# Attention between two feed-forward blocks: the first unit's row maxima from fp32 scores in SBUF, and a new order of steps

**Trace summary.** One profiled execution on the slowest core, in us unless ns is written; L12 is line 12 of the kernel. 1 busy time (PEld: TensorE's weight loads), 2 busy tenths in 40 slices (PEclk: granted clock), 3 DMA queues, 4 the chain that ended last, 5 costly groups with the idle time before them and its releaser, 6 DMA issues.

```text
span 242.9 us, 4986 instructions; the slowest of 8 cores (240.0 to 242.9 us)
## 1 busy us (share of the span) xinstructions
PE 220.4 (91%) x1783; PEld 116.5 (48%) x1783; DVE 178.4 (73%) x599; ACT 133.2 (55%) x303; POOL 68.5 (28%) x135
## 2 busy tenths in 40 slices
PE   6676999797978999989999999999999989789995
PEld 2326867553433434333344434444444555377672
DVE  5997786376837899999998895998700077886943
ACT  3630476223340055728867876876899963205931
POOL 4883460032580123230022023014104450105000
PEclk9997999999976799999999999999999999999999
DMA  4864000000346334114010001000000000000000
GB/s 103 256 189 154 1 1 3 0 0 0 134 119 199 103 99 102 50 33 119 0 25 28 3 3 53 0 0 5 1 7 0 3 0 3 0 0 4 1 3 22
DMA packets 6774, 11.08 MB, mean 46 GB/s; under 512 B 2172, under 2 KB 4572, under 8 KB 6493
## 3 DMA queue, kind: packets, MB, share of 16 engines
q1 hardware_dynamic: 6749, 10.76, 14.8%
HBM read 8.86 MB, written 1.70 MB: 43 GB/s over the span
## 4 chain that ended last, share of the span: by engine, by line
PE 65%; DVE 14%; ACT 8%; issue 4%; DMA 4%; POOL 3%; SPq 2%; DVEq 0%
PE psum L1063 44%; PE psum L1376 14%; ACT shared L946 4%; DVE parts_cmp L652 3%; DVE slots_t L672 2%; ACT shared L1025 2%; DMA q<-qk_parts 2%; PE psum L1386 1%; DMA xa<-in_x 1%; DVE hidden L858 1%; DVE stats L623 1%; PE psum L1151 1%; DMA qk_parts<-parts_cmp 1%; DVE scr L637 1%; POOL rstd L511 1%
## 5 line engine op out<-in xcount | busy, mean ns | idle before, releaser
L858 DVE CUSTOM_DVE_ANT_0 hidden<-psum,diagmask 128x128 bf16<-128x128 f32 (+7 forms) x128 | 89.3, 754 | 12.5 <-PE psum L1063 12.0
L1025 ACT ACTIVATE shared<-psum 128x512 f32<-128x512 f32 x144 | 79.0, 604 | 22.3 <-PE psum L1063 20.6
L1063 PE MATMUL psum<-k,q 72*128 72x512 bf16 (+1 forms) x192 | 50.6, 338 | 3.4 <-DMA q<-qk_parts 2.5
L1063 PE MATMUL psum<-q,k 75*128 75x512 bf16 (+2 forms) x192 | 50.1, 328 | 0.3
L1063 PE MATMUL psum<-ones 128*128 128x512 bf16 x123 | 38.7, 425 | 2.1 <-DVE ones L786 2.1
L1376 PE MATMUL psum<-shared,v 128*32 128x256 f32 (+1 forms) x640 | 39.8, 364 | 0.2 <-POOL shared L583 0.2
L583 POOL TENSOR_SCALAR_AFFINE_SELECT shared<-shared 128x512 f32<-128x512 f32 x32 | 19.8, 635 | 38.9 <-ACT shared L1025 38.7
L1063 PEld LDWEIGHTS psum<-q,k 75*128 75x128 bf16 x192 | 16.4, 97 | 25.9 <-ACT shared L1025 14.1
L1063 PEld LDWEIGHTS psum<-k,q 72*128 72x128 bf16 x192 | 16.4, 100 | 25.6 <-DVE mx L858 13.0
L1376 PEld LDWEIGHTS psum<-shared,v 128*32 128x32 f32 x640 | 15.9, 109 | 16.5 <-issue 9.8
L1063 PEld LDWEIGHTS psum<-ones 128*128 128x128 bf16 x123 | 12.4, 108 | 13.4 <-issue 5.4
(11 more groups left out here) (198 smaller groups left out, 311.9 us busy)
## 6 DMA issues: line engine op xcount, KB each, us to landing
k<-qk_parts SPq DMA_DIRECT2D x24, 96.0 KB
q<-qk_parts SPq DMA_DIRECT2D x24, 96.0 KB
qk_parts<-parts_cmp SPq DMA_DIRECT2D x12, 128.0 KB, 2.4
masks<-in_masks SPq DMA_DIRECT2D x1, 1024.0 KB, 8.2
rope_c<-in_rope SPq DMA_DIRECT2D x1, 1024.0 KB
xa<-in_x SPq DMA_DIRECT2D x2, 256.0 KB, 3.5
fw<-in_fw SPq DMA_DIRECT2D x2, 256.0 KB, 6.0
fwo<-in_fwo SPq DMA_DIRECT2D x1, 256.0 KB, 5.7
```

What stands on the lines that cost most here:

```text
L858: V.tensor_tensor_reduce(out=junk_v[:, x % 3, 0:n], in0=psum[:, first_bank:first_bank + (n + 511) // 512].rearrange("p a c -> p (a c)")[:, ...
L1025: A.activation(p_buf[:, e % CHUNKS_KEPT, n * m:n * m + n, 0:512 // n], bank(BANK_OF["st", e, m][0]).rearrange("p (j q) -> p j q", j=n), AC ...
L1063: return M.matmul(out, w, m, start=start, stop=stop)
```

**Timings so far.**

| | before |
|---|---|
| time, median of 3 (lowest, highest) | 244.95 us (244.75, 245.39) |
| the profiled execution's own time | 244.62 us |
| span of its slowest core, in the profile | 242.9 us |
| spans of all cores | 240.0 to 242.9 us |
| granted TensorE clock of the cores, mean | 0.970 to 0.979 |
| PE busy | 220.4 us (91%) |
| DVE busy | 178.4 us (73%) |
| ACT busy | 133.2 us (55%) |
| POOL busy | 68.5 us (28%) |
| chain that ended last, by engine | PE 65%, DVE 14%, ACT 8%, issue 4%, DMA 4%, POOL 3%, SPq 2% |

**Task.**

```python
x = x + 0.5 * _L0_ffn_ref(_layernorm(x), ...)      # chosen tokens: attention and gelu block
# _L0_attn_ref, on _layernorm(x):
q = q * cos + rotate_half(q) * sin
k = k * cos + rotate_half(k) * sin
scores = jnp.einsum('bhqd,bhkd->bhqk', q, k) / jnp.sqrt(hd)
scores = jnp.where(causal, scores, -jnp.inf)
attn = jax.nn.softmax(scores, axis=-1)
out = jnp.einsum('bhqk,bhkd->bhqd', attn, v)
x = x + (out.transpose(0, 2, 1, 3).reshape(B, T, D) @ Wo.T + bo)
x = x + 0.5 * _L0_ffn_ref(_layernorm(x), ...)
```

**Patch.**

- The first unit's tiles no longer read the bf16 parts that come back from DRAM. Queries and keys of the first half are multiplied in fp32 straight from the rotated rows in SBUF. The rows are laid out anew (head within the group first, then dimension, then group), so that head j of all four groups lies in rows 32j to 32j+31; the queries of the other groups are set to zero by a scale per row, and the four heads of the first group run in four row tiles of 32 rows. The exponents' scores still come from the bf16 parts.
- VectorE takes these 16 maxima right behind the first half's rotation, with the keys' remainder and low parts between them.
- The second half is projected behind the values; ScalarE brings it out of PSUM with the bias, GpSimd multiplies with cosine and sine and adds, and its parts are stored later.
- The loads are reordered (second unit, first unit, third unit), the third unit is now one of the first half, and the step order is remade with 112 tiles instead of 128.

```diff
@@ -44,10 +44,8 @@
 
 
 
-UNITS = [(0, 0), (0, 1), (1, 0), (1, 1), (1, 2), (1, 3), (0, 2), (0, 3)]
-FIRST_LONG = UNITS.index((1, 0))
-
-AHEAD = 3
+UNITS = [(0, 0), (0, 1), (0, 2), (1, 0), (1, 1), (1, 2), (1, 3), (0, 3)]
+BASE_AFTER = (8, 14)
 LAST_OF = [max(u for u, (h, _) in enumerate(UNITS) if h == n) for n in range(2)]
...
+def block_and_head(u, a):
+
+    return divmod(a, HG) if u == 0 else (a % HB, a // HB)
+
+
+def turn_in(h, which):
+
+    return 2 * h + (1 - which if h else which) + 1
...
 STEPS = (
-    "ttttttwtwttwtwtwttwtwtwttwtwtwtxtwtwtmwttwtwtwttwtwtwststswstxstksstpmststkstpkptsstptsstwstksstpptstspkttsptx"
-    "ktmtptptztsstsstsspststspststspststspststsppxststszkmtsstppststksppkststsppststsppststspststszststsppsxtstspst"
-    "stmpkststsppssppkssttkspppststszststsppststspststtsppxtststttsttspststtppkmsttsttstttspxsktstttpkststttsttsppt"
-    "ststpsxsszssppmsssspppmssssppssssskpppskssssskpppsksssppssszkssskTpppksssJssszpkppknppz")
+    "wwwwwwwwwwwxmwwttttttwtwttwtwtwstswsttstswtksttspsxtspksttmtwtkppttttptttststssstxkststsstsktmpkttptpssttsstpt"
+    "ktsptztstssptskptxstpktmptpttzzssttsssstspststsppssttspststsppstxstsppmststksspststskpsktstsppststspststsppsts"
+    "tszststsppstsxtspssttmpkpssttspssttksppkststsppssttsppssttspssttsspsttspxtststttsttsppmsttstttkszststppkssxpps"
+    "kssspppssszssppmssssppssssppssssppsksssppsksssskpppsksszspTpkJssppkpnz")
 BANKS = (
     "01010101010101010101010101010101010101010101010101010101010101010101010101010101010101010101010101010101010101"
-    "012301230123012301230123012301230123012301")
+    "010102310231023102310231023102310231023102")
...
+        rows_of_unit0, q_of_unit0 = sb("rows_of_unit0", [128, 1]), sb("q_of_unit0", [128, TH])
...
+        rq_late, rt_late = (q_set[:, g, 1].rearrange("p j t -> p (j t)").bitcast(f32).rearrange("p (w t) -> p w t", w=2) for g in (3, 2))
+
+        def rotated(which, h):
+            return rq_late[:, which] if h else rq[:, which, 0:TH]
+
+        def rest(which, h):
+            return rt_late[:, which] if h else rt[:, which, 0:TH]
...
-            for h in range(2):
+            def store_half(h):
                 for p in range(PARTS):
-                    for which in range(2):
+                    for which in ((0, 1), (1, 0))[h]:
                         store_part(h, which, p)
+
+            def half_stored(h):
                 for which in range(2):
                     sp.wait_ge(stored_parts[which][h], 16 * PARTS)
-                for u in (range(FIRST_LONG), range(FIRST_LONG, AHEAD))[h]:
-                    load_unit(u)
-
-
-            for u, (h, g) in enumerate(UNITS):
+
+            def load_shift(u):
+                h, g = UNITS[u]
                 sp.wait_ge(st_taken, TAKEN_BEFORE["max", u, 0] + 1)
                 sp.dma_start(q_set[STACK:ROWS, g, h].rearrange("p j (i c) -> p (j i) c", c=128),
                              shift[:, u % 2, :]).then_inc(shift_loaded[u], 16)
-                if u + AHEAD < len(UNITS):
-                    load_unit(u + AHEAD)
+
+            store_half(0)
+            half_stored(0)
+            load_unit(1)
+            load_unit(0)
+            load_shift(0)
+            load_unit(2)
+            store_half(1)
+            load_shift(1)
+            half_stored(1)
+            load_unit(3)
+            load_shift(2)
+            load_unit(4)
+            load_unit(5)
+            for u in range(3, len(UNITS)):
+                load_shift(u)
+                if u + 3 < len(UNITS):
+                    load_unit(u + 3)
...
+            def rotate():
+
+                gp.wait_ge(turned_taken, 1)
+                P.tensor_tensor(rotated(0, 0), rotated(0, 0), rest(0, 0), ALU.add).then_inc(rot_q_ready, 1)
+
+            def multiply_late(which, turn):
+
+                gp.wait_ge(late_taken, 2 * (1 - which) + turn + 1)
+                to = (rotated, rest)[turn](which, 1)
+                P.tensor_tensor(to, to, rope_c[:, turn, TH:T], ALU.mult).then_inc(late_multiplied, 1)
+
+            def rotate_late(which):
+
+                gp.wait_ge(late_multiplied, 2 * (1 - which) + 2)
+                P.tensor_tensor(rotated(which, 1), rotated(which, 1), rest(which, 1), ALU.add).then_inc((rot_q_ready, rot_k_ready)[which], 1)
+
+            def remainder(h):
...
+            rotate()
+            remainder(0)
+            low(0)
+            multiply_late(1, 0)
+            multiply_late(1, 1)
+            rotate_late(1)
+            multiply_late(0, 0)
             for what, u, n in PLAN:
                 if what == "split":
                     max_parts(u)
+                    if u == 0:
+                        multiply_late(0, 1)
+                        rotate_late(0)
+                        remainder(1)
+                        low(1)
...
+            ve.wait_ge(ident_ready, 1)
+            V.tensor_reduce(rows_of_unit0[:], ident[:].rearrange("p (a g) -> p a g", g=G)[:, :, 0], AX.X, ALU.add).then_inc(rows_of_unit0_ready, 1)
...
-            for u in range(2):
-                for turn in range(2):
-                    rotate(u, turn)
-            remainder(0)
-            rotate(2, 0)
-            low(0)
-            rotate(2, 1)
-            for turn in range(2):
-                rotate(3, turn)
-            remainder(1)
-            low(1)
...
+            for which in range(2):
+                for turn in range(2):
+                    rotate(which, turn)
+            for a in range(TILES):
+                if a == HG:
+                    remainder(0)
+                elif a == 2 * HG:
+                    low(0)
+                tile_max(0, a)
+
             for what, u, n in PLAN:
                 if what == "tile":
+                    if (u, n) == (1, TILES // 2):
+                        remainder(1)
+                    elif (u, n) == (2, 0):
+                        low(1)
...
+            def queries_of_unit0():
+
+                ac.wait_ge(rows_of_unit0_ready, 1)
+                ac.wait_ge(rot_q_ready, 1)
+                A.activation(q_of_unit0[:], rotated(0, 0), ACT.Copy, scale=rows_of_unit0[:, 0:1]).then_inc(q_of_unit0_ready, 1)
...
+            def projected_late(which, turn):
+
+                ac.wait_ge(proj_ps, 4 + 2 * (1 - which) + turn + 1)
+                A.activation((rotated, rest)[turn](which, 1), bank(5 - which + 2 * turn), ACT.Identity,
+                             bias=bqk[:, 2 * which + turn:2 * which + turn + 1]).then_inc(late_taken, 1)
+
+            queries_of_unit0()
             tokens_turned(1)
-            high(1)
-            middle(0)
-            middle(1)
-            high(2)
-            high(3)
-            middle(2)
-            middle(3)
+            high(0, 0)
+            high(0, 1)
             values(0)
+            middle(0, 0)
+            middle(0, 1)
             values(1)
+            for which in (1, 0):
+                for turn in range(2):
+                    projected_late(which, turn)
+            high(1, 1)
+            middle(1, 1)
+            high(1, 0)
+            middle(1, 0)
...
-            def project(u):
-
-                h, which = divmod(u, 2)
-                if which == 0:
+            def project(h, which):
+
+                if which == h:
                     pe.wait_ge(xnt_ready, h + 1)
                 for w in range(2):
-                    mm(bank(4 * which + 2 * w + h), wqk[:, 2 * which + w], xnt[:, TH * h:TH * h + TH]).then_inc(proj_ps, 1)
-
-            def project_v(h):
-
-                pe.wait_ge(two_taken, 2 * h + 1)
-                mm(bank(h), ones_row[0:1, :], bv[:], stop=False)
-                for k in range(HB):
-                    last = mm(columns_of(h, k), xnt[:, TH * h + 128 * k:TH * h + 128 * k + 128], wv[:], start=False, stop=(k == HB - 1))
-                last.then_inc(v_ps, 1)
+                    if h and which:
+                        pe.wait_ge((two_taken, turned_taken)[w], 2)
+                    elif h:
+                        pe.wait_ge(v_ready, w + 1)
+                    to = 5 - which + 2 * w if h else 4 * which + 2 * w
+                    mm(bank(to), wqk[:, 2 * which + w], xnt[:, TH * h:TH * h + TH]).then_inc(proj_ps, 1)
+
+            def project_v(h, ks):
+
+                to = 5 + 2 * h
+                if ks[0] == 0:
+                    pe.wait_ge(xnt_ready, h + 1)
+                    mm(bank(to), ones_row[0:1, :], bv[:], stop=False)
+                for k in ks:
+                    last = mm(columns_of(to, k), xnt[:, TH * h + 128 * k:TH * h + 128 * k + 128], wv[:], start=False, stop=(k == HB - 1))
+                if k == HB - 1:
+                    last.then_inc(v_ps, 1)
+
+            def early_tiles(i):
+
+                if i == 0:
+                    pe.wait_ge(q_of_unit0_ready, 1)
+                    pe.wait_ge(rot_k_ready, 1)
+                for j in range(HG):
+                    to, before = TILE_AT[HG * i + j]
+                    if before:
+                        pe.wait_ge(tile_taken, before)
```

(126 more changed lines are left out.)

26 lines of the change are left out of this document (11 added, 15 removed).

**Estimate beforehand.** VectorE's maxima set the pace up to the first exponentials, then PE without a gap. Up to 8.2 us removed, 4 given back, PE some 1 us less, 1 charged: -4 us, 244.95 to about 241.0 us, range 237.5 to 244.8.

**Outcome.** The kernel now needs 14.1% more time.

| | before | after |
|---|---|---|
| time, median (lowest, highest) | 244.94 us (244.75, 245.39) | 279.08 us (278.68, 281.60) |
| span of the slowest core, in the profile | 242.9 us | 277.2 us |
| mean granted clock of the cores | 0.970 to 0.979 | 0.852 to 0.876 |
| PE busy | 220.4 us | 246.0 us |
| DVE busy | 178.4 us | 173.7 us |

The ratio is 1.1412, with a 95% interval of 1.1343 to 1.1481: the change makes the kernel 34 us slower. In some executions, whatever the kernel, some of the cores are held at a lower clock (the kernel before then takes most often 260 to 262 us, at 0.86 on them); such cores are left out of what follows, and the others are called undisturbed.

A forecast was written before the change was run, and what follows sets the result against it.

The forecast's parts named there:

- The first unit's 16 maxima leave the stretch that VectorE bounds, and run from 62 to 73 us: Ahead of the first exponentials: 16 row maxima need no parts or DRAM trip and fill VectorE earlier, removing up to 8.2 us.
- The keys' low parts, the loads and the first tile slip by 4 us: Start of the scores: VectorE makes low parts behind eight maxima, at 68.3 us instead of 64.30, giving back 4 us.
- The first exponentials come 4 us earlier, at 83.3: After the first unit's maxima: the gain and the slip sum to about -4 us, 83.3 instead of 87.5 us.
- The second half's parts are stored near 87 us and the first long load lands near 96; I charge 1 us: First long unit: parts stored behind the second unit's maxima, load near 96 us, tile due at 94 or 95; costs 1 us.
- What reaches the first chunk earlier ends earlier, as TensorE has no gap behind it: From the first chunk to the output projection: PE has no gap, so the 4 us gained earlier shortens the whole kernel.
- The strongest other side: the row tiles run in turn, the stores slip, the long unit waits 5 us more, 246.5 us: First unit to first long unit: serial row tiles, later stores, some 5 us more wait, 246.5 us; slower overall got 0.13.

**Why the prediction was wrong.**

The main cause of the 34 us is TensorE's clock: it is the largest part that a run takes out by itself, 15.6 us. From 78 us to between 134 and 159 us, depending on the core, the clock stands at 0.50 but for a few microseconds, while from 110 us on TensorE is what sets the pace: 227 matmul records in 48 us, where the changed kernel with filler matmuls at three waits and the second half's parts reordered, its clock at 1.00, passes 397 in the same 48 us. Leaving the fillers out of that version and nothing else costs 15.6 us (257.0 to 272.7 us), and in one execution without them, two cores of the same program took 251.8 us at a mean clock of 0.929 and 270.0 us at 0.855. Adding fillers alone to the changed kernel brought its undisturbed cores from 268 to 277 us down to 256 to 264.

Of the rest, 6.4 us went with the reorder alone (279.1 to 272.7; some of it may be clock as well), and 11.5 us are left when the clock is held at 1.00 (257.0 against 245.5 us). Part of these are the fillers themselves, which put off the first chunk of turned scores by some 4 us; the rest is not taken apart. The traces show waits there. In the changed kernel waits are also what leaves TensorE idle for 3 to 5 us where its clock falls or stays down, ahead of the first tile, of the first chunk and of the first long unit. The waits:

- A copy on ScalarE stood behind work that had nothing to do with it. The first unit's turned maxima were ready at 74 us and copied at 85.87. Moving the copy, and the second half's parts with it, gave the 6.4 us.
- The stores of the new layout ran at a DMA share of 0.27 instead of 0.40, and the last store of each half landed 5.00 and 7.73 us behind its issue, where the first half's took 2.36 before. With the stores described by 32 rows (the same bytes, to other rows) the first tile came 2.5 us earlier on the core that was read.
- The first long unit's load landed at 109.6 us. VectorE and TensorE had run dry by 107.3.

Point by point:

- *The first unit's 16 maxima leave the stretch that VectorE bounds, and run from 62 to 73 us.* Right: they ran from 61.04 to 72.7 us, and their split came 9.5 us earlier. The row tiles ran together, not in turn: four heads of 512 columns took 1.35 us, where two projections of 512 columns took 1.98.
- *The keys' low parts, the loads and the first tile slip by 4 us.* The size was right by luck: the first tile ran at 78.41 us, forecast 77.9. The low parts were ready at 66.5 us, not 68.3; the slower landing of the stores (5.00 us for the last, not 2.36), which I took over from before unread, made up for it. The slowest dimension of the new store was in the diff.
- *The first exponentials come 4 us earlier, at 83.3.* This step failed first: 89.08 us. I had followed VectorE and the loads, and not ScalarE's own order between the maxima and the exponentials.
- *The second half's parts are stored near 87 us and the first long load lands near 96; I charge 1 us.* Low parts at 94.45 us, stores landed 7.73 us later, load landed at 109.6. An error of 13.6 us, and it fell where TensorE had no other work.
- *What reaches the first chunk earlier ends earlier, as TensorE has no gap behind it.* This is the step that failed by 32.7 of the 34 us. It took the duration of the stretch from the first chunk to the last tile, 86.1 us before, for a constant. It was a duration at a clock of 1.00, judged by one row of 10 us; on the slowest core it measured 118.8 us after, and with the clock held at 1.00 by fillers and the second half's parts reordered 93.8. So some 25 of the 32.7 us went with the low clock and the waits that these edits remove, and some 8 us stay at full clock: the new order of steps is slower there as well. The profile before had the warning: behind the idle time from 71.5 to 73.9 us its clock was 0.50 until 81.7, while VectorE set the pace. The prediction put no price on it.
- *The strongest other side: the row tiles run in turn, the stores slip, the long unit waits 5 us more, 246.5 us.* The stores did slip and the long unit did wait, with VectorE and TensorE idle from 107.3 to 109.9 us; the price was not the wait but the clock that stood at 0.50 behind it.

The Trainium skill, "TensorE: Matmul & The Clock Gate", Part 1, states that the default state is the throttled one and that activity releases it. The fall behind the idle time ahead of the first tile agrees: no matmul ran from 76 to 78 us, with the clock at 0.81 in the mean, and it was 0.50 after. That activity gives the clock back is only half borne out, and here the measurement decides: from 110 to 158 us the engine was busy 47.74 of 48.00 us and the clock did not rise; it rose at 159.

**What to carry to other kernels.**

Where a stage is bound by TensorE, ask of every change whether it leaves the engine idle just ahead of that stage: three idle stretches of 3 to 5 us each here went with up to 80 us at half speed, and cost more than their length. While another engine sets the pace a low clock is cheap: the kernel before without its fillers ran 26 us at 0.50 and lost 4 us, all of it behind its first chunk, where TensorE was busy throughout. When work is moved, walk through every engine's own order to the first thing that the critical path needs from it, as a copy of 0.25 us can stand 12 us behind someone else's operand. And read the slowest dimension of each DMA whose layout changes.

**What the runs showed of the hardware that I had not expected.**

- A busy engine did not get its clock back. In the changed kernel TensorE was at 0.50 for 48 us with 47.74 us busy. In the kernel before, the clock was back 7.5 us after it fell; without its fillers it took 26 us. What decides it was not tried.
- It differs between cores of one execution: with the parts reordered and no fillers, it was back for good at 100 us on one core and at 152 us on another, which run the same products in the same order. So the kind of product alone does not decide it.
- The clock also fell with no idle time just ahead of it. On core 0 of the kernel before it stood at 0.50 from 68 to 71 us, with TensorE busy for all of 61 to 71 us. Why is open; so idle time is not shown to be the only thing that brings it down.
